# A recommendation tower: fp32 products put together in PE's slots, second layer in six slots instead of nine

## The chip, the cores and the metric

The kernel runs on one core of a Trainium2 chip. The metric is the device time of one execution in microseconds; lower is better. PE is TensorE (PEld its weight loads), DVE is VectorE, ACT is ScalarE, POOL is GpSimd, SP is SyncE.

## The reference

2048 samples, 39 embedding tables with rows of 16 numbers, a two-layer cross network (CIN) and a top network of three layers. All data are fp32.

```python
e = jnp.stack([tbl_f[ids[:, f]] for f in range(39)], axis=1)      # (2048, 39, 16)
# cross network, W0 (39*39, 128), W1 (39*128, 128)
X0 = Xi = e; res = []
for W in (W0, W1):
    z = jnp.einsum('bmd,bnd->bdmn', X0, Xi).reshape(B, D, -1)
    Xi = jnp.einsum('bdp,po->bod', z, W)
    res.append(Xi)
z = jnp.sum(jnp.concatenate(res, axis=1), axis=-1)                # (2048, 256)
h = jnp.concatenate([z, dense_ctx], axis=1)                       # (2048, 272)
h = jnp.maximum(h @ W_top1 + b_top1, 0.0)                         # 512
h = jnp.maximum(h @ W_top2 + b_top2, 0.0)                         # 256
y = h @ W_top3                                                    # (2048, 1)
```

## The kernel before, in words

The batch is cut into 16 tiles of 128 samples, a tile into 4 quarters of 32 samples. The first CIN layer needs all pairs of fields; a product of two fields comes from the square of their sum. The 768 pairs that PE handles this way are 6 fills of 128 pairs, so a tile has 24 fills (`STEP`) and the kernel 384 (`ALL`).

One fill on its way through the engines: PE sums the pairs (`sum_pairs`, L418, a product of 512 columns into one of three banks `zps`); ScalarE squares them twice, once rounded (L564, `zh`) and once in place (L565); VectorE takes the rounded part off (`low_square`, L749, `zl`); PE multiplies both parts with the weights (`layer1`, L430 to L432, with L427 once in a quarter). These four or five products are fp32r, as are the group sums below.

Behind a quarter's six fills its result x1 is turned: VectorE copies it (`copy_x1`, L754), PE turns it (`turn_x1`, L437, four fp32 transposes), ScalarE casts the high part (L614), VectorE makes the low part (`low_x1`, L759). With it PE makes four group sums (`sum_g`, L450 to L452), which VectorE copies to `gt` (`copy_g`, L769).

When all 16 groups of a tile are in `gt`, the network of that tile follows, in fp32: the second CIN layer (`layer2`, L463, 39 products of 128 columns, one for each field), ScalarE's copy of the result `r2` (L594), the first top layer (`top1`, L475 to L477, four chunks of three products, of which L477 is bf16; relu by ScalarE, L598), the second (`top2`, L486, eight products; relu L603), the third (`top3`, L494, two products) and ScalarE's copy of y (L609). An fp32 product appears as two rows (passes) in the trace.

A tile's input must be turned before its first fill: ScalarE and VectorE lay it out and split it (`lay_out`, `split_x`, L731 to L735), PE turns it in four parts (`turn_x`, L409, four transposes each, turns 0 to 3), VectorE copies each part to `x2t` (`copy_x2t`, L743). `turn_fills` says before which fills of the tile ahead the four turns stand: before 23, 24, 24, 24 for tiles 1 and 2, before 21, 22, 23, 24 for tile 3, before 19, 20, 22, 23 for tiles 4, 5 and 12 to 15, before 16, 18, 20, 22 for tiles 6 to 11 (24 is fill 0 of the next tile). Turns and pair sums share the three banks in the order in which they stand; each waits until the one three places ahead has been read. Fill 0 of a tile waits for all four copies as well.

The order of each engine is written out by one loop over s. An iteration is called a slot here, counted from 0 to 23 within a tile: at slot s PE sums fill s + 2 (with the turns that stand before it), runs `layer1` of fill s - 1, and then the parts that are due. `since(s, lag, every)` and `network(s, lag)` say what is due: `layer2` of a tile starts in slot 10 of the tile after it (`L2_FROM`) and has nine parts, one in each slot, `top1` in slots 20 and 21, `top2` in 23 and 24 (slot 0 of the next tile), `top3` in 26. ScalarE's and VectorE's loops run over the same s with lags of their own: the copy of r2 at 21 (`R2`), the relus at 24 and 27, the cast of x1 at every sixth iteration from 5 (`HIGH`: 5, 11, 17, 23), `low_x1` in the same ones, `copy_g` of the four groups at 7 to 10 of every six. Within an iteration ScalarE does the network's instructions first, then the cast, the laying out and the squares; VectorE does `copy_x1`, `copy_g`, `low_x1`, `split_x`, `copy_x2t` and `low_square`. The network of tile 14 (`HELD`) is put off by `HOLD` slots, so that PE has work beside the last tile's chain; it uses a bank of its own.

Of the kernel before, what the change touches and what calls it, by code (L numbers as in the profile page):

```python
# [12 lines left out]
P = 128  # L13
BATCH, FIELDS, D = 2048, 39, 16
# [7 lines left out]
FILLS = PAIRS // P  # L22
# [16 lines left out]
H1, H2 = 512, 256  # L39

PARTS = 3
TERMS = ((0, 0), (0, 1), (0, 2), (1, 0), (1, 1), (2, 0))
# [7 lines left out]

TURN, HIGH, LOW, SUM = 2, 5, 5, 5

L2_FROM, L2_SLOTS, TOP1, TOP2, TOP3 = 10, 9, 20, 23, 26
R2, H1_AT, H2_AT, Y_AT = 21, 24, 27, 29

HELD = TILES - 2
HOLD = 12
SLOTS = ALL + Y_AT + 1

TENS = (2, 10, 13, 16, 19, 22, 26, 32, 35, 37)  # L60
# [26 lines left out]
def dlrm_tower(nc, ids, ids_looked, pick, lanes, tens, eights, lane_ids, dense_t, tables, select, select_t, w0_first, w0_second, w1, w_top1, b_top1, w_top2, b_top2, w_top3, y):  # L87
    with ExitStack() as ctx:
        def sb(name, shape, dt=F32):
            return ctx.enter_context(nc.sbuf_tensor(name, shape, dt))  # L90
# [4 lines left out]
        def sem(name):  # L95
            return ctx.enter_context(nc.semaphore(name))
# [13 lines left out]
        gt = [sb(f"gt{u}", [P, MX, P]) for u in range(2)]  # L110
        r2 = sb("r2", [P, P])
        h1 = sb("h1", [P, H1 // P, P])
# [8 lines left out]
        wt1 = sb("wt1", [P, 2, H1])  # L121
        wt1c = sb("wt1c", [DK + PARTS, H1], BF16)
        wt2 = sb("wt2", [P, H1 // P, H2])
        wt3 = sb("wt3", [P, H2 // P, 1])
        b2_sb = sb("b2_sb", [P, H2 // P])
        dense = sb("dense", [DK + PARTS, BATCH], BF16)
# [45 lines left out]
        w1_in, top_in = sem("w1_in"), sem("top_in")  # L172
        pads_made = sem("pads_made")
        whole_in, parts_made, parts_left, parts_out = sem("whole_in"), sem("parts_made"), sem("parts_left"), sem("parts_out")
        terms_in, biases_in = sem("terms_in"), sem("biases_in")
# [11 lines left out]
        r2_summed, r2_copied = sem("r2_summed"), sem("r2_copied")  # L187
        h1_summed, h1_made = sem("h1_summed"), sem("h1_made")
        h2_summed, h2_made = sem("h2_summed"), sem("h2_made")
# [3 lines left out]
        def wait(eng, semaphore, value):  # L193

            if value > 0:
                eng.wait_ge(semaphore, value)
# [9 lines left out]
        def turns_before(s):  # L206

            t, n = divmod(s, STEP)
            behind = [(t, k) for k in range(TX) if n == 0 and t > 0 and turn_fills(t)[k] == STEP]
            return behind + [(t + 1, k) for k in range(TX) if t + 1 < TILES and turn_fills(t + 1)[k] == n]  # L210
# [47 lines left out]
        def since(s, lag, every):  # L258

            n, at = divmod(s - lag, every)  # L260
            return n - 1, at == 0 and 1 <= n <= ALL // every

        def network(s, lag):

            t, due = since(s, lag, STEP)
            if due and t != HELD:
                return t, True
            t, due = since(s, lag + HOLD, STEP)
            return t, due and t == HELD

        def top_bank(t):
            return zps[0] if t == HELD else mps
# [87 lines left out]
        def _(pe):  # L360
# [29 lines left out]
            for n in range(JOBS):  # L390
# [5 lines left out]
                if n == W0_JOB:  # L396
                    pe.wait_ge(w0_halved, 1)
                    pe.wait_ge(selt_in, 16)
                    for c in range(FILLS):
                        last = pe.matmul(mps[0:FIELDS, 0:CH], selt[:, c, :], w0[:, c, :], start=(c == 0), stop=(c == FILLS - 1))  # L400
# [33 lines left out]
            def turn_x1(i):  # L434
                pe.wait_ge(x1t_copied, i + 1)
                for a in range(GQ):
                    last = pe.transpose(x1ps[i % 2][:, a * CH:(a + 1) * CH],  # L437
                                        x1t[:, a, :, :].rearrange("n d e -> n (d e)"), ident[:])
                last.then_inc(x1_turned, 1)
# [14 lines left out]
            def layer2(t, n):  # L454
                if n == 0:
                    pe.wait_ge(w1_in, 16)
                    pe.wait_ge(g_copied, GROUPS * (t + 1))
                    if t - 1 == HELD:
                        pe.wait_ge(r2_copied, t)
                    else:  # L460
                        wait(pe, y_copied, t)
                for m in range(n * FIELDS // L2_SLOTS, (n + 1) * FIELDS // L2_SLOTS):
                    last = pe.matmul(mps[:, 0:P], w1_sb[:, m, :], gt[t % 2][:, m, :], start=(m == 0), stop=(m == FIELDS - 1))  # L463
                if n == L2_SLOTS - 1:
                    last.then_inc(r2_summed, 1)

            def top1(t, n):
                if n == 0:
                    pe.wait_ge(terms_in, 16 * 2 * len(TERMS))
                    pe.wait_ge(biases_in, 16 * PARTS)  # L470
                    pe.wait_ge(top_in, 16 * 4)
                    pe.wait_ge(r2_copied, t + 1)
                for k in (2 * n, 2 * n + 1):
                    cols = slice(k * P, (k + 1) * P)
                    pe.matmul(top_bank(t)[:, cols], wt1[:, 0, cols], gt[t % 2][:, FIELDS, :], start=True, stop=False)  # L475
                    pe.matmul(top_bank(t)[:, cols], wt1[:, 1, cols], r2[:], start=False, stop=False)  # L476
                    last = pe.matmul(top_bank(t)[:, cols], wt1c[:, cols], dense[:, t * P:(t + 1) * P], start=False, stop=True)  # L477
                if n == 1:
                    last.then_inc(h1_summed, 1)

            def top2(t, k):
                if k == 0:
                    pe.wait_ge(h1_made, t + 1)
                cols = slice(k * P, (k + 1) * P)
                for c in range(H1 // P):
                    last = pe.matmul(top_bank(t)[:, cols], wt2[:, c, cols], h1[:, c, :], start=(c == 0),  # L486
                                     stop=(c == H1 // P - 1))
                if k == H2 // P - 1:
                    last.then_inc(h2_summed, 1)

            def top3(t):
                pe.wait_ge(h2_made, (H2 // P) * (t + 1))
# [21 lines left out]
            for s in range(SLOTS):  # L514
                if s + AHEAD < ALL:
                    for t, k in turns_before(s + AHEAD):
                        turn_x(t, k)
                    sum_pairs(s + AHEAD)
                if 1 <= s <= ALL:
                    layer1(s - 1)  # L520
                i, due = since(s, TURN, FILLS)
                if due:
                    turn_x1(i)
                for a in range(GQ):
                    i, due = since(s, SUM + a, FILLS)
                    if due:
                        sum_g(i, a)
                for n in range(L2_SLOTS):
                    t, due = network(s, L2_FROM + n)
                    if due:  # L530
                        layer2(t, n)
                for n in range(2):
                    t, due = network(s, TOP1 + n)
                    if due:
                        top1(t, n)
                    t, due = network(s, TOP2 + n)
                    if due:
                        top2(t, n)
                t, due = network(s, TOP3)
                if due:  # L540
                    top3(t)
# [314 lines left out]
```

## Time and profile before

| | us |
|---|---|
| median of 3 runs | 832.0 (830.62 to 832.09) |
| the profiled execution | 831.61 |
| its span | 829.4 |
| PE busy | 800.1 (96%) |
| PEld busy | 703.2 (85%) |
| DVE busy | 546.9 (66%) |
| ACT busy | 522.5 (63%) |
| POOL busy | 543.2 (66%) |
| mean granted clock of TensorE | 0.996 |

Busy time counts an engine's instructions; waits and the issue of DMAs are not in it. The page's chain that ended last is PE for 93% of the span and DVE for 4%. A matmul's end is modelled, so the distance from one start to the next tells more than the duration of one. In the timeline an idle time stands in brackets behind the instruction that ended it, with the instruction that released it.

### The profile page before, as it was taken

How to read it: one execution, taken by the hardware profiler on the slowest of the kernel's cores; microseconds unless marked ns; L12 is line 12 of the kernel's file. 1: busy time of each engine (PE TensorE's matmuls, PEld its weight loads, DVE VectorE, ACT ScalarE, POOL GpSimd, SP SyncE). 2: the span in 40 equal slices, each digit the busy share in tenths (PEclk: the TensorE clock that was granted, in tenths of full speed). 3: DMA queues.
4: the chain of work that ended last, by engine and by line, in shares of the span. 5: the costliest groups of instructions: out<-in, count | busy, mean ns of one | idle time of the engine just before them, and what ended most of it. 6: DMA issues, size and time to landing. Idle time of an engine off the chain costs nothing.

```text
span 829.4 us, 13676 instructions
## 1 busy us (share of the span) xinstructions
PE 800.1 (96%) x4942; PEld 703.2 (85%) x4942; DVE 546.9 (66%) x1009; ACT 522.5 (63%) x1011; POOL 543.2 (66%) x570
## 2 busy tenths in 40 slices
PE   6879898989999999999999999999999999999998
PEld 4558697878988989898988989898898989898897
DVE  5868756656667676666757666666766676666840
ACT  6549655656666575756657575766657575765821
POOL 6777777777777777777777777777777777400000
PEclk9989999999999999999999999999999999999999
DMA  5732212121211212121212112121121212111000
GB/s 132 192 89 40 70 24 70 24 57 21 71 23 24 70 23 61 23 65 24 70 23 71 24 23 56 23 71 23 24 71 23 63 22 63 21 61 20 17 1 1
DMA packets 67005, 38.95 MB, mean 47 GB/s; under 512 B 50768, under 2 KB 63041, under 8 KB 66938
## 3 DMA queue, kind: packets, MB, share of 16 engines
q1 hardware_dynamic: 48890, 33.43, 15.0%
q0 software_dynamic: 18048, 4.66, 7.1%
q8 instruction: 39, 0.64, 0.3%
q14 instruction: 28, 0.23, 0.1%
HBM read 22.04 MB, written 15.99 MB: 46 GB/s over the span
## 4 chain that ended last, share of the span: by engine, by line
PE 93%; DVE 4%; issue 1%; DMA 1%; ACT 1%; SPq 0%; ACTq 0%; DVEq 0%
PE mps L463 17%; PE zps L418 11%; PE x1ps L430 11%; PE x1ps L431 11%; PE x1ps L432 11%; PE gps L452 5%; PE gps L450 5%; PE gps L451 5%; PE x1ps L437 3%; PE mps L486 3%; PE zps L409 3%; PE x1ps L427 2%; PE mps L475 2%; PE mps L476 2%; DVE gps L668 1%; PE gps L381 1%
## 5 line engine op out<-in xcount | busy, mean ns | idle before, releaser
L355 POOL DMA_INDIRECT emb<-tbl_dram,ids_all x564 | 542.6, 962 | 172.9 <-issue 171.7
L564 ACT ACTIVATE zh<-zps 128x512 fp32r<-128x512 f32 x384 | 229.4, 597 | 158.2 <-PE zps L418 156.7
L749 DVE TENSOR_TENSOR zl<-zps,zh 128x512 fp32r<-128x512 f32 x384 | 263.0, 685 | 56.1 <-ACT zps L565 53.7
L565 ACT ACTIVATE zps<-zps 128x512 f32<-128x512 f32 x384 | 229.0, 596 | 0.0
L769 DVE COPY gt<-gps 128x320 f32<-128x320 f32 x256 | 125.0, 489 | 147.3 <-PE gps L452 145.5
L418 PE MATMUL zps<-x2t,sel 80*128 80x512 f32 x384 | 170.3, 444 | 4.4 <-DVE x2t L743 3.8
L463 PE MATMUL mps<-gt,w_sb 128*128 128x128 f32 x1248 | 161.4, 275 | 0.0
L463 PEld LDWEIGHTS mps<-gt,w_sb 128*128 128x128 f32 x1248 | 156.6, 191 | 4.0 <-issue 0.2
L430 PE MATMUL x1ps<-zh,w0h 128*128 128x512 f32 x384 | 152.6, 397 | 0.0
L431 PE MATMUL x1ps<-zh,w0l 128*128 128x512 f32 x384 | 151.9, 396 | 0.0
L432 PE MATMUL x1ps<-zl,w0h 128*128 128x512 f32 x384 | 150.4, 392 | 0.0
L431 PEld LDWEIGHTS x1ps<-zh,w0l 128*128 128x128 f32 x384 | 73.0, 190 | 16.7
L432 PEld LDWEIGHTS x1ps<-zl,w0h 128*128 128x128 f32 x384 | 72.3, 188 | 17.1
L418 PEld LDWEIGHTS zps<-x2t,sel 80*128 80x128 f32 x384 | 72.8, 190 | 14.3 <-DVE x2t L743 5.2
L450 PE MATMUL gps<-xdiag,x 128*128 128x320 f32 x256 | 84.8, 331 | 0.0
L452 PE MATMUL gps<-xdiag,x 128*128 128x320 f32 x256 | 79.7, 311 | 0.0
L451 PE MATMUL gps<-xdiag,x 128*128 128x320 f32 x256 | 79.6, 311 | 0.0
L430 PEld LDWEIGHTS x1ps<-zh,w0h 128*128 128x128 f32 x384 | 73.1, 190 | 5.7
L754 DVE COPY x1t<-x1ps 128x512 f32<-128x512 f32 x64 | 44.0, 688 | 34.4 <-PE x1ps L432 33.6
L614 ACT CAST x<-x1ps 128x512 fp32r<-128x512 f32 x64 | 37.4, 584 | 32.7 <-PE gps L452 32.7
L450 PEld LDWEIGHTS gps<-xdiag,x 128*128 128x128 f32 x256 | 48.2, 188 | 8.4
L451 PEld LDWEIGHTS gps<-xdiag,x 128*128 128x128 f32 x256 | 48.3, 189 | 8.0
(95 smaller groups left out, 732.6 us busy)
## 6 DMA issues: line engine op xcount, KB each, us to landing
xrows<-x SPq DMA_DIRECT2D x16, 960.0 KB, 3.8
xdiag<-xrows SPq DMA_DIRECT2D x256, 40.0 KB
emb<-tbl_dram,ids_all POOLq DMA_INDIRECT x564
wt<-w_top_dram SPq DMA_DIRECT2D x2, 512.0 KB
gt<-tens_dram SPq DMA_DIRECT2D x1, 781.2 KB
gt<-w_first_dram SPq DMA_DIRECT2D x1, 384.0 KB, 12.2
dense<-part_rows SPq DMA_DIRECT2D x6, 64.0 KB
gt<-w_second_dram SPq DMA_DIRECT2D x1, 320.0 KB
```

Of the source, the lines that this page charges most:

```text
L355: pool.indirect_dma_start(emb[u][:, f, :], None, tables[f], bass.IndirectOffsetOnAxis(ap=ids_all[:, t, f:f + 1], axis=0)).then_inc(emb_in[ ...
L418: pe.matmul(zps[n % ZBANKS][:], sel[:, c * P:(c + 1) * P], x2t[t % 2][0:XK, q, :, :].rearrange("k d b -> k (d b)"), start=True, stop=True) ...
L430: pe.matmul(out, w0h[:, c, :], zh[:, k, :], start=False, stop=False)
L431: pe.matmul(out, w0l[:, c, :], zh[:, k, :], start=False, stop=False)
L432: pe.matmul(out, w0h[:, c, :], zl[:, k, :], start=False, stop=(c == FILLS - 1)).then_inc(x1_summed, 1)
L450: pe.matmul(out, x1[:, 0, a, :], high, start=True, stop=False)
L451: pe.matmul(out, x1[:, 0, a, :], low, start=False, stop=False)
L463: last = pe.matmul(mps[:, 0:P], w1_sb[:, m, :], gt[t % 2][:, m, :], start=(m == 0), stop=(m == FIELDS - 1))
L564: act.activation(zh[:, s % ZRING, :], src, ACT.Square).then_inc(zh_made, 1)
L565: act.activation(src, src, ACT.Square).then_inc(zf_made, 1)
L749: dve.tensor_tensor(zl[:, s % ZRING, :], src, zh[:, s % ZRING, :], ALU.subtract).then_inc(zl_made, 1)
L769: dve.tensor_copy(gt[t % 2][:, :, g * GB:(g + 1) * GB], gps[a % 2][:, 0:GB * MX].rearrange("n (b m) -> n m b", b=GB)).then_inc(g_copied, 1)
```

## The change

The second layer has six parts of six or seven products instead of nine of four or five, in slots 10, 12, 14, 16, 18 and 20 (`L2_AT`). Each top layer is one part: `top1` in slot 22, `top2` in 24, `top3` in 26. In a slot the group sum now stands ahead of the turn of x1, so that the turn and the network's products follow each other. In `top1` the bf16 product of every second chunk is the first of its three instead of the last. ScalarE's copy of r2 goes from iteration 21 to 23, its first relu from 24 to 25; the second stays at 27. `HOLD` is 10 instead of 12.

```diff
--- before.py
+++ after.py
@@ -50,11 +50,11 @@
 
 TURN, HIGH, LOW, SUM = 2, 5, 5, 5
 
-L2_FROM, L2_SLOTS, TOP1, TOP2, TOP3 = 10, 9, 20, 23, 26
-R2, H1_AT, H2_AT, Y_AT = 21, 24, 27, 29
+L2_AT, TOP1, TOP2, TOP3 = (10, 12, 14, 16, 18, 20), 22, 24, 26
+R2, H1_AT, H2_AT, Y_AT = 23, 25, 27, 29
 
 HELD = TILES - 2
-HOLD = 12
+HOLD = 10
 SLOTS = ALL + Y_AT + 1
 
 TENS = (2, 10, 13, 16, 19, 22, 26, 32, 35, 37)
@@ -459,34 +459,36 @@
                         pe.wait_ge(r2_copied, t)
                     else:
                         wait(pe, y_copied, t)
-                for m in range(n * FIELDS // L2_SLOTS, (n + 1) * FIELDS // L2_SLOTS):
+                for m in range(n * FIELDS // len(L2_AT), (n + 1) * FIELDS // len(L2_AT)):
                     last = pe.matmul(mps[:, 0:P], w1_sb[:, m, :], gt[t % 2][:, m, :], start=(m == 0), stop=(m == FIELDS - 1))
-                if n == L2_SLOTS - 1:
+                if n == len(L2_AT) - 1:
                     last.then_inc(r2_summed, 1)
 
-            def top1(t, n):
-                if n == 0:
-                    pe.wait_ge(terms_in, 16 * 2 * len(TERMS))
-                    pe.wait_ge(biases_in, 16 * PARTS)
-                    pe.wait_ge(top_in, 16 * 4)
-                    pe.wait_ge(r2_copied, t + 1)
-                for k in (2 * n, 2 * n + 1):
+            def top1(t):
+
+                pe.wait_ge(terms_in, 16 * 2 * len(TERMS))
+                pe.wait_ge(biases_in, 16 * PARTS)
+                pe.wait_ge(top_in, 16 * 4)
+                pe.wait_ge(r2_copied, t + 1)
+                for k in range(H1 // P):
                     cols = slice(k * P, (k + 1) * P)
-                    pe.matmul(top_bank(t)[:, cols], wt1[:, 0, cols], gt[t % 2][:, FIELDS, :], start=True, stop=False)
-                    pe.matmul(top_bank(t)[:, cols], wt1[:, 1, cols], r2[:], start=False, stop=False)
-                    last = pe.matmul(top_bank(t)[:, cols], wt1c[:, cols], dense[:, t * P:(t + 1) * P], start=False, stop=True)
-                if n == 1:
-                    last.then_inc(h1_summed, 1)
-
-            def top2(t, k):
-                if k == 0:
-                    pe.wait_ge(h1_made, t + 1)
-                cols = slice(k * P, (k + 1) * P)
-                for c in range(H1 // P):
-                    last = pe.matmul(top_bank(t)[:, cols], wt2[:, c, cols], h1[:, c, :], start=(c == 0),
-                                     stop=(c == H1 // P - 1))
-                if k == H2 // P - 1:
-                    last.then_inc(h2_summed, 1)
+                    out = top_bank(t)[:, cols]
+                    if k % 2:
+                        pe.matmul(out, wt1c[:, cols], dense[:, t * P:(t + 1) * P], start=True, stop=False)
+                    pe.matmul(out, wt1[:, 0, cols], gt[t % 2][:, FIELDS, :], start=(k % 2 == 0), stop=False)
+                    last = pe.matmul(out, wt1[:, 1, cols], r2[:], start=False, stop=(k % 2 == 1))
+                    if k % 2 == 0:
+                        pe.matmul(out, wt1c[:, cols], dense[:, t * P:(t + 1) * P], start=False, stop=True)
+                last.then_inc(h1_summed, 1)
+
+            def top2(t):
+                pe.wait_ge(h1_made, t + 1)
+                for k in range(H2 // P):
+                    cols = slice(k * P, (k + 1) * P)
+                    for c in range(H1 // P):
+                        last = pe.matmul(top_bank(t)[:, cols], wt2[:, c, cols], h1[:, c, :], start=(c == 0),
+                                         stop=(c == H1 // P - 1))
+                last.then_inc(h2_summed, 1)
 
             def top3(t):
                 pe.wait_ge(h2_made, (H2 // P) * (t + 1))
@@ -518,24 +520,24 @@
                     sum_pairs(s + AHEAD)
                 if 1 <= s <= ALL:
                     layer1(s - 1)
-                i, due = since(s, TURN, FILLS)
-                if due:
-                    turn_x1(i)
                 for a in range(GQ):
                     i, due = since(s, SUM + a, FILLS)
                     if due:
                         sum_g(i, a)
-                for n in range(L2_SLOTS):
-                    t, due = network(s, L2_FROM + n)
+
+                i, due = since(s, TURN, FILLS)
+                if due:
+                    turn_x1(i)
+                for n, lag in enumerate(L2_AT):
+                    t, due = network(s, lag)
                     if due:
                         layer2(t, n)
-                for n in range(2):
-                    t, due = network(s, TOP1 + n)
-                    if due:
-                        top1(t, n)
-                    t, due = network(s, TOP2 + n)
-                    if due:
-                        top2(t, n)
+                t, due = network(s, TOP1)
+                if due:
+                    top1(t)
+                t, due = network(s, TOP2)
+                if due:
+                    top2(t)
                 t, due = network(s, TOP3)
                 if due:
                     top3(t)
```

First place: PE in tile 13, from turn 0 of tile 14 (L409) in slot 17 to the pair sums of fill 20 (L418) in slot 18. Before:

```order
L409 MATMUL zps<-ident,x 120x128 x4
L418 MATMUL zps<-x2t,sel 128x512
L430 MATMUL x1ps<-zh,w0h 128x512
L431 MATMUL x1ps<-zh,w0l 128x512
L432 MATMUL x1ps<-zl,w0h 128x512
L450 MATMUL gps<-xdiag,x 128x320
L451 MATMUL gps<-xdiag,x 128x320
L452 MATMUL gps<-xdiag,x 128x320
L463 MATMUL mps<-gt,w_sb 128x128 x4
L409 MATMUL zps<-ident,x 120x128 x4
L418 MATMUL zps<-x2t,sel 128x512
```

Now:

```order
L409 MATMUL zps<-ident,x 120x128 x4
L418 MATMUL zps<-x2t,sel 128x512
L430 MATMUL x1ps<-zh,w0h 128x512
L431 MATMUL x1ps<-zh,w0l 128x512
L432 MATMUL x1ps<-zl,w0h 128x512
L450 MATMUL gps<-xdiag,x 128x320
L451 MATMUL gps<-xdiag,x 128x320
L452 MATMUL gps<-xdiag,x 128x320
L409 MATMUL zps<-ident,x 120x128 x4
L418 MATMUL zps<-x2t,sel 128x512
```

The four second-layer products (L463) between slot 17's group sum and turn 1 are gone; the pair sums of fill 20, which use the bank of turn 0, follow the group sum with only the turn between.

Second place: PE in tile 13, from slot 20's turn of x1 (L437) or group sum (L450 to L452) on. Before (the other two chunks of L475 to L477 follow at the end of slot 21, and then fill 0 of tile 14):

```order
L437 MATMUL x1ps<-ident,x1t 128x128 x4
L450 MATMUL gps<-xdiag,x 128x320
L451 MATMUL gps<-xdiag,x 128x320
L452 MATMUL gps<-xdiag,x 128x320
L475 MATMUL mps<-gt,wt 128x128
L476 MATMUL mps<-r,wt 128x128
L477 MATMUL mps<-dense,wt1c 128x128
L475 MATMUL mps<-gt,wt 128x128
L476 MATMUL mps<-r,wt 128x128
L477 MATMUL mps<-dense,wt1c 128x128
L409 MATMUL zps<-ident,x 120x128 x4
L418 MATMUL zps<-x2t,sel 128x512
```

Now, up to the pair sums of fill 0 (the last row, slot 22):

```order
L450 MATMUL gps<-xdiag,x 128x320
L451 MATMUL gps<-xdiag,x 128x320
L452 MATMUL gps<-xdiag,x 128x320
L437 MATMUL x1ps<-ident,x1t 128x128 x4
L463 MATMUL mps<-gt,w_sb 128x128 x7
L409 MATMUL zps<-ident,x 120x128 x4
L418 MATMUL zps<-x2t,sel 128x512
L430 MATMUL x1ps<-zh,w0h 128x512
L431 MATMUL x1ps<-zh,w0l 128x512
L432 MATMUL x1ps<-zl,w0h 128x512
L418 MATMUL zps<-x2t,sel 128x512
```

The group sum has gone ahead of the turn of x1, seven second-layer products stand where half of the first top layer stood, and slot 21 has no products of the network.

Third place: ScalarE, tile 13. Before, from the copy of r2 (L594) on:

```order
L594 COPY r<-mps 128x128
L564 ACTIVATE zh<-zps 128x512
L565 ACTIVATE zps<-zps 128x512
L564 ACTIVATE zh<-zps 128x512
L565 ACTIVATE zps<-zps 128x512
L614 CAST x<-x1ps 128x512
L564 ACTIVATE zh<-zps 128x512
```

Now, from the squares of fill 22 on (the copy is L596, the cast of x1 L616, the squares L566 and L567):

```order
L566 ACTIVATE zh<-zps 128x512
L567 ACTIVATE zps<-zps 128x512
L596 COPY r<-mps 128x128
L616 CAST x<-x1ps 128x512
L566 ACTIVATE zh<-zps 128x512
L567 ACTIVATE zps<-zps 128x512
```

The copy has moved behind two more fills' squares and stands directly ahead of the cast of x1.

## Rows read from the trace of the kernel before

**Rows 1.** Page, part 1: busy us (share of the span) and instructions of each engine.

```profile
PE 800.1 (96%) x4942; PEld 703.2 (85%) x4942; DVE 546.9 (66%) x1009; ACT 522.5 (63%) x1011; POOL 543.2 (66%) x570
```

**Rows 2.** Waits of PE: who waited <- for whom: total us, times, longest us.

```profile
PE zps L409 <- DVE x L735: 5.1, 3, 2.4
...
PE zps L418 <- DVE x2t L743: 3.8, 4, 1.1
```

**Rows 3.** Timeline, PE: start us, duration us, operation; eight fp32 passes between fp32r products.

```profile
302.60 0.39 PE L418 MATMUL zps<-x2t,sel 80*128 80x512 f32 x1
302.83 0.40 PE L430 MATMUL x1ps<-zh,w0h 128*128 128x512 f32 x1
...
303.53 1.05 PE L463 MATMUL mps<-gt,w_sb 128*128 128x128 f32 x8
...
304.65 0.40 PE L430 MATMUL x1ps<-zh,w0h 128*128 128x512 f32 x1
```

**Rows 4.** Timeline, PE: the first two chunks of the top network's first layer.

```profile
706.71 0.38 PE L475 MATMUL mps<-gt,wt 128*128 128x128 f32 x2
...
707.21 0.44 PE L475 MATMUL mps<-gt,wt 128*128 128x128 f32 x2
```

**Rows 5.** Timeline, slots 17 and 18 of tile 13, PE and DVE.

```profile
698.94 1.05 PE L463 MATMUL mps<-gt,w_sb 128*128 128x128 f32 x8
699.14 0.49 DVE L769 COPY gt<-gps 128x320 f32<-128x320 f32 x1 [1.12 <-PE gps L452]
699.55 0.68 DVE L743 CAST x2t<-zps 120x512 fp32r<-120x512 f32 x1
...
699.83 0.60 PE L409 MATMUL zps<-ident,x 128*120 128x128 f32 x4
...
700.28 0.50 PE L418 MATMUL zps<-x2t,sel 80*128 80x512 f32 x1
```

**Rows 6.** Timeline, slots 18 to 22 of tile 13, PE, ACT and DVE.

```profile
701.76 1.28 PE L463 MATMUL mps<-gt,w_sb 128*128 128x128 f32 x10
...
703.08 0.27 ACT L594 COPY r<-mps 128x128 f32<-128x128 f32 x1 [1.17 <-PE mps L463]
...
703.31 0.60 ACT L564 ACTIVATE zh<-zps 128x512 fp32r<-128x512 f32 x1
...
706.96 0.59 ACT L614 CAST x<-x1ps 128x512 fp32r<-128x512 f32 x1 [0.53 <-PE gps L452]
...
707.77 0.60 PE L409 MATMUL zps<-ident,x 128*120 128x128 f32 x4
...
708.51 0.68 DVE L759 TENSOR_TENSOR x<-x1ps,x 128x512 fp32r<-128x512 f32 x1
...
709.11 0.68 DVE L743 CAST x2t<-zps 120x512 fp32r<-120x512 f32 x1
709.13 0.38 PE L475 MATMUL mps<-gt,wt 128*128 128x128 f32 x2
...
710.16 0.48 PE L418 MATMUL zps<-x2t,sel 80*128 80x512 f32 x1
```

**Rows 7.** Timeline, slots 12 to 14 of tile 5, PE and DVE.

```profile
306.61 0.48 PE L418 MATMUL zps<-x2t,sel 80*128 80x512 f32 x1
...
309.10 0.48 PE L418 MATMUL zps<-x2t,sel 80*128 80x512 f32 x1
...
310.97 0.69 DVE L749 TENSOR_TENSOR zl<-zps,zh 128x512 fp32r<-128x512 f32 x1 [0.23 <-ACT zps L565]
...
312.04 0.47 PE L418 MATMUL zps<-x2t,sel 80*128 80x512 f32 x1
```

**Rows 8.** Timeline, PE: fill 0's pair sums behind the last turn, tiles 2 and 3.

```profile
138.20 0.50 PE L418 MATMUL zps<-x2t,sel 80*128 80x512 f32 x1 [1.10 <-DVE x2t L743]
...
189.15 0.50 PE L418 MATMUL zps<-x2t,sel 80*128 80x512 f32 x1 [0.78 <-DVE x2t L743]
```

**Rows 9.** Busy time in a stretch where PE waits: PE, PEld, DVE, ACT, POOL, granted clock, DMA.

```profile
83.60:86.00 2.40, 0.06 (x1) 0.00 (x0) 2.27 (x4) 1.39 (x4) 2.06 (x2) 1.00 0.09 7
```

## The prediction

> **What bounds the kernel now.** I read the page's busy shares first, then PE's waits, then the timeline at the places where the order changes. PE is busy 96% of the span [rows 1], and behind the start-up its waits are few: 5.1 us in three waits for a tile's first turn (L409) and 3.8 us in four waits for the copies of turned tiles (L418 behind L743) [rows 2]. Nothing covers PE, so a microsecond of its work saved is one gained, and a wait put into its stream is one lost. The question is therefore twofold: what does a change of the product's kind cost, and what did the moved products hide?
>
> **What goes.** The number of products stays the same. Back from fp32 to fp32r there are 268 changes before and 178 after (counted in the order): 90 fewer. One costs next to nothing. From the first of eight fp32 passes to the second fp32r product behind them it is 304.65 - 303.53 = 1.12 us; eight passes at 0.111 and one fp32r step of 0.23 (302.60 to 302.83) make 1.12 [rows 3]. The price lies between 0.00 and 0.01; 90 times that is at most 0.9 us, and I take 0.6.
>
> The bf16 product (L477) does show a price. The first chunk of three products takes 0.50 us (706.71 to 707.21), the second, whose first product follows a bf16 one, 0.56 (707.21 to 707.77) [rows 4, 6]. So 0.06 is paid behind a bf16 product. The old order pays it four times in each of 16 tiles, less ten places where a turn follows (I take these as free), 54 in all; the new one, with the bf16 products in pairs, 32 times. 22 x 0.06 = 1.3 us. Of this and the above I take 1.8 us together. No row shows two bf16 products in a row: the second costs between 0.06, as now, and 0.11, an fp32 pass. I take 0.06, since in either order the load before it stands behind a product that starts on time; the other end takes 32 x 0.05 = 1.6 us of the gain back.
>
> Here the Trainium skill bears ("TensorE: Matmul & The Clock Gate", section "Weight-path perf modes"): a load of 128 weight columns is fast where the type isn't fp32. By it the second bf16 load hides behind the first product, which leaves the sum as it is; if it were not so, the 1.6 us would be lost. No run here shows a pair yet.
>
> **What the moved products hid.** Four second-layer products (eight passes) last 699.83 - 698.94 = 0.89 us [rows 5], so one is 0.223. The new table puts six or seven in slots 10, 12, ... 20 and none in the odd slots.
>
> *Slot 18, tiles 4, 5, 12 to 15.* The turns of these six tiles stand before fills 19, 20, 22 and 23. The pair sums of fill 20 take the bank of turn 0, so they wait for its copy (L743), and on VectorE this stands behind the copy of slot 17's group (L769), which had idled 1.12 us for PE's sum [rows 5]. The release is thus tied to the end of that sum: sum's end 698.94, copy of turn 0 over at 699.55 + 0.68 = 700.23, pair sums at 700.28. Between lie the four L463 products and the turn, and PE already arrives about 0.1 us early. Slot 17 has no products now: PE arrives 0.89 us sooner and the release doesn't move. 6 x 0.89 = 5.3 us. Queued behind the waiting pair sums is everything on PE.
>
> *Slot 22, the same six tiles.* Two moves meet. ScalarE's copy of r2 (L594) moves from iteration 21 to 23, where the order now shows it directly ahead of the cast of x1 (L614); and the last seven products, which it waits for, stand at the end of slot 20, behind the turn of x1. Call E the end of these. Ten passes from 701.76 would let the next product start at 702.87; the copy starts at 703.08, 0.21 later, and the next ScalarE instruction 0.23 after it [rows 6]. So the cast, which ran at 706.96, before slot 21 began at 707.77, starts at E + 0.44. It takes 0.59; about 0.1 later VectorE's low part (L759) starts, 0.60 after that (708.51 to 709.11) the copy of turn 3, which takes 0.68, and 0.05 later fill 0 of the next tile may be summed: E + 2.46. PE gets there at E + 1.36 (707.77 to 709.13, turn, pair sums and first layer), since slot 21 has no top products any more [rows 6]. Before there was no wait (709.79 against 710.16). New wait: 1.1 us, six times 6.6 us. Bounds for both places: 0 if something unseen delays PE there, 1.3 each if ScalarE must first finish a fill's squares (0.6 each).
>
> *Slot 14, tiles 6 to 11.* Fill 16's pair sums need the low part of fill 14. From the start of slot 12 it is over at 310.97 + 0.69 + 0.05 - 306.61 = 5.10 us. PE arrives at 312.04 - 306.61 = 5.43; slot 12 gains two products (+0.45), slot 13 loses four (-0.89): 4.99 [rows 7]. A wait of 0.11, six times 0.7 us.
>
> *Tiles 1 to 3.* Their turns already wait. The group's sum now stands before the turn of x1, so the copy and the split of x behind it come about 0.35 us sooner in tiles 1 and 2; more products lie before tile 2's first turn (gain 0.5) and tile 3's (0.2). But half of the first top layer (0.50 + 0.56 = 1.06 us) used to lie beside the chain of copies that fill 0 waits for, 1.10 us in tile 2 and 0.78 in tile 3 [rows 4, 8]; it comes behind them now, and the waits grow by about 0.8 and 0.9. Together +0.3, between -1 and +2.
>
> The tail keeps its chain: last sum, second layer, r2, three top layers. HOLD 10 in place of 12 keeps thirteen products between the last turn of x1 and its sum.
>
> Sum: 831.6 us (the profiled execution, 0.4 under the median of the three runs) - 1.8 + 5.3 + 6.6 + 0.7 + 0.3 = 842.7 us.
>
> **Rivals.**
> *The waits don't come (not slower).* Both big terms rest on releases tied to PE's own earlier product. If VectorE's copy in slot 18, or the low part in slot 22, ran about 0.9 and 1.1 us sooner relative to PE than I reckon, nothing would be lost there. For it: VectorE is busy only 66% and had idled 1.12 us before L769. Against it: that idling ends with PE's sum, so it moves with PE [rows 5]. The result is 842.7 - 5.3 - 6.6 = 830.8 us; the kernel isn't slower once less than 0.9 us of the 11.9 remains. Chance 0.09.
> *One of the two.* If only slot 22's wait is hidden, 836.1; if only slot 18's, 837.4. The one in slot 22 rests on five links, so it is the weaker. Chance 0.12.
> *More waits.* Bursts of 1.56 us and slots without any leave ScalarE with two squares (0.6 each) for a fill whose products on PE take 0.93. If each of the 14 networks met one more wait of 0.5 us in slots 11, 15 or 19: 842.7 + 7 = 849.7. Against it: in slots 3 and 4, where neither order has anything extra, PE doesn't wait now [rows 2]. Chance 0.06.
> *The clock falls.* In a stretch of 2.40 us in which PE was busy 0.06 us, the granted clock stayed 1.00, its upper level [rows 9]; the new waits are half as long. If it did fall behind each of twelve waits and slots 18 or 22, 2.3 us long, ran at half speed, the time would be 842.7 + 27 = 870. Chance 0.01. The same page of the Trainium skill has that as a second way to lose the clock, by small idle times between groups ("A second HAM failure mode: psum-queue depth-cycling"); the row speaks against it here.
>
> **How the numbers follow.** The forecast has 0.72, the rivals 0.09, 0.12, 0.06 and 0.01. The predicted time is 842.7. Its own range is 840 to 845; the one-wait cases reach to 836, so the range is 835.5 to 846.5 and leaves out the first, third and fourth rival. A measurement of this kernel tells 0.2% (1.7 us) from no change. The case without the waits, 830.8, lies at -0.1%: I give 0.04 to faster, 0.06 to the same (it takes a little from the case of one wait) and 0.90 to slower.
>
> **What would show it.** In the new profile PE's waits should hold a row L418 behind DVE's x2t copy with some sixteen waits in place of four, 14 to 17 us in place of 3.8, six near 1.0 us in slot 18 and six near 1.1 in slot 22. ScalarE's cast of x1 should start 0.23 us after the copy of r2 once in each tile. The three L409 waits should shrink to about 3.6 us. The top network's first layer should take about 2.1 us in one piece, against 1.06 twice. The prediction is wrong if PE's busy time falls by much more than 2 us (a change of kind costs more than rows 3 show), or if fills 20 and 0 start without a wait.

## The result and the profile after

The changed kernel takes 846.65 us in the median of six runs (844.76 to 848.35), the kernel before 831.66 in six runs beside it: a ratio of 1.0174, 95% interval 1.0158 to 1.019. That is 15.0 us more; 11.1 more were forecast. The measured time lies 0.15 us above the upper end of the stated range of 835.5 to 846.5, so at its edge (as the ratio 1.0174 on the 832.0 us of the three runs before the change it would be 846.5, the end itself). The profiled execution took 848.0 us, its span 845.8.

PE's line of the page (busy us, share of the span, instructions):

```profile
PE 808.3 (96%) x4942; PEld 709.2 (84%) x4942; DVE 547.0 (65%) x1009; ACT 520.7 (62%) x1011; POOL 544.4 (64%) x570
```

and PE's waits (who waited for whom: total us, times, longest us), which answer to [rows 2]; VectorE's and ScalarE's line numbers are two higher than before, and the first top layer is L477 to L481:

```profile
PE zps L418 <- DVE x2t L745: 13.6, 16, 1.7
...
PE zps L409 <- DVE x L737: 3.6, 3, 1.9
```

Sixteen waits for copies of turned tiles stand where four stood, 13.6 us in place of 3.8. The three waits for a first turn have shrunk from 5.1 to 3.6 us. PE still counts as 96% busy, and its busy time is 8.2 us longer for the same products: a record runs on to its modelled end, so that the profile calls only a part of a wait idle (0.79 of 0.96 us in slot 22 below), and products at a lower clock, of which more below, last longer. The waits below are therefore worked out from starts.

From here on a tile is named by its slots, from its slot 0 (the pair sums of its fill 2) to slot 0 of the next, and that distance is its length. The six tiles in which tiles 4, 5 and 12 to 15 are turned are thus 3, 4 and 11 to 14 ("the six tiles"); those in which 6 to 11 are turned are 5 to 10 ("the six middle tiles").

Slots 17 and 18 of tile 3, which answer to [rows 5] (the timeline: start us, duration us, operation; idle time before it in brackets):

```profile
228.38 0.60 PE L409 MATMUL zps<-ident,x 128*120 128x128 f32 x4
228.57 0.49 DVE L771 COPY gt<-gps 128x320 f32<-128x320 f32 x1 [1.31 <-PE gps L452]
...
228.98 0.68 DVE L745 CAST x2t<-zps 120x512 fp32r<-120x512 f32 x1
...
229.72 0.50 PE L418 MATMUL zps<-x2t,sel 80*128 80x512 f32 x1 [0.74 <-DVE x2t L745]
```

No second-layer product stands between slot 17's sum and the turn. PE has the turn done and waits until 229.66, when VectorE has copied turn 0, behind the copy of the group. With 0.36 us for a turn without a wait, 229.72 - 228.38 - 0.36 = 0.98 us are lost; in the kernel before it was 0.1.

Slots 20 to 22 of the same tile, which answer to [rows 6]:

```profile
236.40 1.73 PE L463 MATMUL mps<-gt,w_sb 128*128 128x128 f32 x14
...
237.96 0.60 PE L409 MATMUL zps<-ident,x 128*120 128x128 f32 x4
238.16 0.27 ACT L596 COPY r<-mps 128x128 f32<-128x128 f32 x1 [2.04 <-PE mps L463]
...
238.32 0.59 ACT L616 CAST x<-x1ps 128x512 fp32r<-128x512 f32 x1
...
238.94 0.69 DVE L761 TENSOR_TENSOR x<-x1ps,x 128x512 fp32r<-128x512 f32 x1 [1.10 <-ACT x L616]
239.10 0.40 PE L432 MATMUL x1ps<-zl,w0h 128*128 128x512 f32 x1
...
239.55 0.68 DVE L745 CAST x2t<-zps 120x512 fp32r<-120x512 f32 x1
...
240.29 0.50 PE L418 MATMUL zps<-x2t,sel 80*128 80x512 f32 x1 [0.79 <-DVE x2t L745]
...
240.63 0.40 PE L430 MATMUL x1ps<-zh,w0h 128*128 128x512 f32 x1
```

Here E, the end of the second layer, is 237.96. The copy of r2 (L596) runs at E + 0.20, the cast directly behind it at E + 0.36, the low part at E + 0.98, the copy of turn 3 at E + 1.59, and fill 0's pair sums at E + 2.33. PE had finished the first layer at 239.33, E + 1.37. The wait is 0.96 us, and the next product starts 0.34 us behind fill 0's (240.63), where one fp32r product follows another after 0.23 [rows 3]: 1.07 us are lost.

Slots 13 and 14 of tile 6, which answer to [rows 7]:

```profile
365.94 0.69 DVE L751 TENSOR_TENSOR zl<-zps,zh 128x512 fp32r<-128x512 f32 x1 [0.24 <-ACT zps L567]
...
366.14 0.60 PE L409 MATMUL zps<-ident,x 128*120 128x128 f32 x4
...
366.69 0.50 PE L418 MATMUL zps<-x2t,sel 80*128 80x512 f32 x1
...
367.02 0.40 PE L430 MATMUL x1ps<-zh,w0h 128*128 128x512 f32 x1
```

From the turn to the pair sums it is 0.55 us instead of 0.36: 0.19 us of wait, where the low part of fill 14 ends at 366.63; and the next product comes 0.33 later in place of 0.31 (as in slot 17 of tile 3, from the pair sums at 226.91 to the next product at 227.22), so 0.21 us are lost.

The first top layer, in one piece in slot 22:

```profile
241.33 0.39 PE L478 MATMUL mps<-gt,wt 128*128 128x128 f32 x2
...
241.78 0.22 PE L481 MATMUL mps<-dense,wt1c 99*128 99x128 bf16 x1
...
241.84 0.22 PE L477 MATMUL mps<-dense,wt1c 99*128 99x128 bf16 x1
...
241.89 0.44 PE L478 MATMUL mps<-gt,wt 128*128 128x128 f32 x2
...
242.39 0.39 PE L478 MATMUL mps<-gt,wt 128*128 128x128 f32 x2
```

Two bf16 products in a row take 0.06 us each (241.78 to 241.84 to 241.89), and the fp32 product behind the pair pays the extra 0.06 once, as forecast. The whole layer takes 2.1 us (241.33 to 243.4), as forecast too. Two of the signs named came out smaller: 13.6 us of waits where 14 to 17 were expected, and 0.16 us from the copy of r2 to the cast where 0.23 was.

One thing was not in the sum. Busy time in five stretches (us, then PE, PEld, DVE, ACT, POOL, the granted clock, DMA share, GB/s):

```profile
86.00:92.00 6.00, 4.51 (x20) 3.83 (x20) 5.25 (x9) 2.90 (x7) 4.48 (x6) 0.72 0.50 173
180.00:189.00 9.00, 6.88 (x47) 5.87 (x45) 5.57 (x10) 3.65 (x8) 6.87 (x8) 1.00 0.43 119
189.00:192.00 3.00, 2.66 (x12) 2.36 (x13) 0.97 (x2) 1.09 (x2) 2.08 (x4) 0.71 0.24 33
192.00:195.00 3.00, 3.00 (x18) 2.81 (x17) 0.00 (x0) 0.68 (x2) 2.39 (x3) 0.72 0.08 8
195.00:200.00 5.00, 5.00 (x34) 4.56 (x34) 2.68 (x5) 3.13 (x8) 3.78 (x5) 1.00 0.10 7
```

The clock, 1.00 in all of the old kernel's loop, averages 0.72, 0.71 and 0.72 in three of them: for a part of each it stood at its lower level of 1.2 GHz. The first is in tile 0, the other two are in the slot of tile 2 that holds the whole first top layer, just behind that tile's longest wait for a copy.

### The profile page after: what moved, and what is told of

Its sections match the earlier page's. It is cut to its first block, busy times and chain, and to the rows that moved or that the text cites. A ratio compares the mean times of both kernels' runs of the same rounds, so it can differ in the third digit from the quotient of the medians.

```text
span 845.8 us, 13676 instructions
## 1 busy us (share of the span) xinstructions
PE 808.3 (96%) x4942; PEld 709.2 (84%) x4942; DVE 547.0 (65%) x1009; ACT 520.7 (62%) x1011; POOL 544.4 (64%) x570
## 4 chain that ended last, share of the span: by engine, by line
PE 92%; DVE 5%; issue 1%; ACT 1%; DMA 1%; SPq 0%; ACTq 0%
PE mps L463 16%; PE zps L418 12%; PE x1ps L430 11%; PE x1ps L431 10%; PE x1ps L432 10%; PE gps L452 5%; PE gps L450 4%; PE gps L451 4%; PE x1ps L437 3%; PE mps L489 3%; PE zps L409 3%; PE mps L478 2%; PE x1ps L427 2%; DVE x2t L745 2%; PE mps L479 2%
## 5 line engine op out<-in xcount | busy, mean ns | idle before, releaser
L566 ACT ACTIVATE zh<-zps 128x512 fp32r<-128x512 f32 x384 | 229.4, 597 | 156.4 <-PE zps L418 155.7
L567 ACT ACTIVATE zps<-zps 128x512 f32<-128x512 f32 x384 | 228.8, 596 | 0.0
L418 PE MATMUL zps<-x2t,sel 80*128 80x512 f32 x384 | 169.2, 441 | 14.2 <-DVE x2t L745 13.6
L463 PE MATMUL mps<-gt,w_sb 128*128 128x128 f32 x1248 | 154.2, 275 | 0.0
L463 PEld LDWEIGHTS mps<-gt,w_sb 128*128 128x128 f32 x1248 | 149.8, 192 | 2.7 <-issue 0.2
L431 PE MATMUL x1ps<-zh,w0l 128*128 128x512 f32 x384 | 151.9, 396 | 0.0
L418 PEld LDWEIGHTS zps<-x2t,sel 80*128 80x128 f32 x384 | 72.7, 190 | 28.3 <-DVE x2t L745 19.2
L431 PEld LDWEIGHTS x1ps<-zh,w0l 128*128 128x128 f32 x384 | 73.2, 191 | 16.8
L452 PE MATMUL gps<-xdiag,x 128*128 128x320 f32 x256 | 80.0, 313 | 0.0
L451 PE MATMUL gps<-xdiag,x 128*128 128x320 f32 x256 | 79.5, 311 | 0.0
L450 PE MATMUL gps<-xdiag,x 128*128 128x320 f32 x256 | 79.5, 310 | 0.0
L761 DVE TENSOR_TENSOR x<-x1ps,x 128x512 fp32r<-128x512 f32 x64 | 44.2, 690 | 24.0 <-ACT x L616 24.0
L450 PEld LDWEIGHTS gps<-xdiag,x 128*128 128x128 f32 x256 | 48.1, 188 | 11.2
L616 ACT CAST x<-x1ps 128x512 fp32r<-128x512 f32 x64 | 37.5, 586 | 22.9 <-PE x1ps L437 22.8
```

The source lines that it names most:

```text
L418: pe.matmul(zps[n % ZBANKS][:], sel[:, c * P:(c + 1) * P], x2t[t % 2][0:XK, q, :, :].rearrange("k d b -> k (d b)"), start=True, stop=True) ...
L431: pe.matmul(out, w0l[:, c, :], zh[:, k, :], start=False, stop=False)
L450: pe.matmul(out, x1[:, 0, a, :], high, start=True, stop=False)
L451: pe.matmul(out, x1[:, 0, a, :], low, start=False, stop=False)
L566: act.activation(zh[:, s % ZRING, :], src, ACT.Square).then_inc(zh_made, 1)
L567: act.activation(src, src, ACT.Square).then_inc(zf_made, 1)
```

## The experiments

Theory: the change of order costs time by waits alone. Two of them, in slots 18 and 22 of six tiles, hang on the order of instructions on VectorE and ScalarE; what the grouping saves is near nothing. Rivals: larger bursts and whole top layers cost by themselves; a change of kind costs more than the distances between starts tell.

**1. Cast ahead of the copy of r2.** The changed kernel, ScalarE's loop:

```diff
-                t, due = network(s, R2)
-                if due:
-                    act.wait_ge(r2_summed, t + 1)
-                    act.copy(r2[:], mps[:, 0:P]).then_inc(r2_copied, 1)
...
                 i, due = since(s, HIGH, FILLS)
                 if due:
                     ...
+                t, due = network(s, R2)
+                if due:
+                    ...
```

> The changed kernel with one edit on ScalarE: within an iteration the copy of r2 comes behind the cast of x1 instead of ahead of it. Theory (two releases tied to ScalarE's and VectorE's order): the wait of fill 0's pair sums in slot 22, 0.96 us in each of six tiles, goes, the one in slot 18 stays; with a little gain in tiles 2 and 3 the time falls by 6 to 7.5 us against the changed kernel, to about 839.5 to 840.5. Rival (the loss is in the number or size of the bursts, or in ScalarE's squares): the wait stays or moves to the next fill and the time stays within 2 us of 846.6.

Measured: 837.65 us, ratio to the kernel before 1.0069 (1.0051 to 1.0087). PE's waits:

```profile
PE zps L418 <- DVE x2t L745: 8.8, 10, 1.4
```

Six waits and 4.8 us fewer. The time fell 9.0 us below the changed kernel's first median, more than the 6 to 7.5 expected. Six waits account for 5.6 us (each of the six tiles went from 49.32 to 48.39 us) and tile 2 for 2.0 (53.37 to 51.40), of which 0.4 is a shorter wait before fill 0 (1.36 instead of 1.72 us idle) and 1.6 the clock, which did not fall there.

**2. Copies of the turned tile ahead of the copies of group sums.** VectorE's loop:

```diff
+                if s < ALL:
+                    for t, k in turns_before(s):
+                        copy_x2t(t, k)
                 for a in range(GQ):
                     i, due = since(s, SUM + a + 2, FILLS)
                     if due:
                         copy_g(i, a)
...
                 if s < ALL:
-                    for t, k in turns_before(s):
-                        copy_x2t(t, k)
                     low_square(s)
```

(`low_x1` goes ahead of both, so that slot 22's chain keeps its length.)

> The changed kernel with one edit on VectorE: the copies of the turned tile come ahead of the copies of the group sums (still behind the low part of x1). Theory: the wait of fill 20's pair sums in slot 18, 0.99 us in each of six tiles, goes (5.9 us), the one in slot 22 stays at 0.96: about 840.5. Rival (the copy of turn 0 is late for another reason, such as ScalarE's squares): the wait in slot 18 stays.

Measured: 837.37 us, ratio 1.0081 (1.0059 to 1.0102).

```profile
PE zps L418 <- DVE x2t L745: 8.5, 9, 1.7
```

Seven waits fewer: slot 18's in six tiles and tile 2's in slot 20. The six tiles last 48.34 us instead of 49.32. Again the whole fell further, by 9.3 us, than the 6 expected; tile 2 gave 2.6 us (50.77), by the missing wait of 1.0 us and by the clock, which did not fall there, although the wait before fill 0 is as long as in the changed kernel:

```profile
186.14 0.50 PE L418 MATMUL zps<-x2t,sel 80*128 80x512 f32 x1 [1.72 <-DVE x2t L745]
```

What is gone is the idle time in slot 20, some 7 us ahead of it.

**3. Both.**

> Both edits together. Theory: the gains add up, 12 to 14 us less than the changed kernel: 833 to 835, so that the order of the products by itself costs what is left of the waits in slot 14 (1.1 us in six tiles together) and in tiles 1 to 3, less what fewer changes of kind give. The clock in the second half of tile 2, at 0.71 in two stretches of the changed kernel, should come back to 1.00 if the longer wait there (1.97 us) made it fall. Rival: the remaining distance to the kernel before is over 5 us, since larger bursts cost by themselves.

Measured: 831.59 us in ten runs, ratio 0.9995 (0.9978 to 1.0012).

```profile
PE zps L418 <- DVE x2t L745: 3.6, 3, 1.4
PE zps L409 <- DVE x L737: 3.6, 3, 1.9
```

Three waits of either kind are left, all before tile 3, and the loss is gone. The granted clock stays at 1.00 from the loop's start to its end, and tile 2 lasts 50.37 us. The order of the products on PE is the changed kernel's to the last instruction. So the rival, a remainder of over 5 us, falls. That larger parts and whole top layers cost nothing is not shown by it: this run has two better orders of copies than the kernel before, and experiment 8, nine parts with one of them, is 3.2 us faster. By the tiles' lengths the difference is 0.17 us in each of the six tiles, 0.2 in each of the six middle tiles (slot 14's wait, which neither edit takes away) and 0.8 in tile 15 and the tail. The whole came out 1.4 us below the 833 to 835 expected.

**4. Products spread.** In four of the six slots the first two second-layer products stand between the first layer's three:

```diff
                 pe.matmul(out, w0h[:, c, :], zh[:, k, :], start=False, stop=False)
+                between(0)
                 pe.matmul(out, w0l[:, c, :], zh[:, k, :], start=False, stop=False)
+                between(1)
                 pe.matmul(out, w0h[:, c, :], zl[:, k, :], start=False, stop=(c == FILLS - 1)).then_inc(x1_summed, 1)
```

> As the kernel with both edits, and in four of the six slots with second-layer products the first two of them stand between the three fp32r products of the first layer, one in each gap: some 116 more changes from fp32 back to fp32r, the same products in the same slots. Theory (a change costs 0.00 to 0.01 us): between 0 and 1.2 us more than with both edits. Rival (a change costs about 0.1 us, as the longer first fp32r record of 0.48 in place of 0.39 us suggests): 10 us or more above it.

Measured: 831.8 us in ten runs, ratio 0.9995 (0.9982 to 1.0007), the same as without it. PE in tile 5 (L431, L433 and L435 are the first layer here, L467 the second):

```profile
304.33 0.40 PE L431 MATMUL x1ps<-zh,w0h 128*128 128x512 f32 x1
304.57 0.38 PE L467 MATMUL mps<-gt,w_sb 128*128 128x128 f32 x2
304.71 0.48 PE L433 MATMUL x1ps<-zh,w0l 128*128 128x512 f32 x1
305.03 0.38 PE L467 MATMUL mps<-gt,w_sb 128*128 128x128 f32 x2
305.16 0.48 PE L435 MATMUL x1ps<-zl,w0h 128*128 128x512 f32 x1
```

From the first fp32 pass at 304.57 to the one of the next gap at 305.03 are 0.46 us, two passes at 0.111 and one fp32r step of 0.23: nothing is left for the changes of kind. Tiles 2 to 15 together last 0.1 us longer than in experiment 3, with 8 more changes back in each. Tiles 0 and 1 of this profile last 0.8 and 0.5 us longer: in tile 0 the granted clock was at its lower level for 3.4 us, and in tile 1 the wait for tile 2's first turn was 0.88 us instead of 0.41. The medians of ten runs each don't show it. A change costs below 0.01 us, and the rival with 0.1 us is out. In the same rows the fp32r product behind fp32 passes shows 0.48 us and one behind its own kind 0.40. That is the modelled end and no cost.

**5. The changed kernel again.**

> The changed kernel once more, unedited, for a second profile. Theory A (the part of the loss that the waits don't explain, about 2.5 us, is the clock): the granted clock falls again behind the long waits of tiles 1 to 3, in tile 2's slot 22 (1.97 us wait) at least, where a profile costs 1.6 us more. Theory B (the fall in the first profile was chance): no fall in tile 2, and the time of that execution is some 2 us shorter, near 844 to 845. The twelve waits of 0.96 and 0.99 us are there in either case.

Measured: 845.39 us, ratio 1.017 (1.015 to 1.019). Its profiled execution has the waits again (sixteen, 13.9 us), and the clock around tile 2's slot 22:

```profile
178.00:187.00 9.00, 6.54 (x45) 5.58 (x45) 5.86 (x10) 2.95 (x7) 6.84 (x8) 1.00 0.39 96
187.00:190.00 3.00, 3.00 (x14) 2.64 (x13) 0.69 (x1) 1.09 (x2) 2.39 (x3) 0.51 0.16 28
190.00:192.00 2.00, 2.00 (x15) 1.91 (x15) 0.00 (x0) 0.42 (x1) 1.39 (x3) 0.88 0.02 4
```

It fell again, in the same slot, and not in tile 0, where the first profile had shown it as well. Tile 2 lasts 53.34 us, as in the first (53.37). That is theory A; the time of this execution, 845.15 us, is nevertheless near what B named, because tile 0 kept its clock and the loop started earlier (below).

**6. Waits filled.** The changed kernel with products that nobody reads:

```diff
                     for t, k in turns_before(s + AHEAD):
                         turn_x(t, k)
+                    if s == STEP - 2:
+                        keep_busy(3)
+                    if s in (2 * STEP - 2, 3 * STEP - 2):
+                        pe.wait_ge(r2_copied, s // STEP)
+                        keep_busy(5)
                     sum_pairs(s + AHEAD)
```

> The changed kernel with products that nobody reads put into the waits before fill 0 of tiles 1, 2 and 3 (three, five and five fp32r products of 512 columns, 0.7 and 1.1 us, in waits of about 1.0, 1.4 and 2.0 us). By the work alone nothing changes. Theory A (the clock falls because of these waits): the clock stays at 1.00 behind the start-up and the time is 1.5 to 3 us under the changed kernel's 846.6. Theory B: the clock falls as often as before, or never did, and the time is the same within 1 us.

Measured: 844.45 us, ratio 1.0159 (1.014 to 1.0179). The same stretches:

```profile
176.00:185.00 9.00, 8.17 (x52) 6.80 (x50) 5.44 (x10) 3.77 (x8) 6.87 (x8) 1.00 0.44 126
185.00:188.00 3.00, 2.52 (x18) 2.34 (x19) 1.11 (x2) 1.09 (x2) 2.17 (x3) 1.00 0.20 33
188.00:190.00 2.00, 2.00 (x15) 1.79 (x14) 0.00 (x0) 1.17 (x3) 1.61 (x2) 1.00 0.09 8
```

The clock stays at 1.00, and tile 2 lasts 51.77 us, 1.57 less than in experiment 5, with more products in it. This speaks for theory A in this tile: the clock fell because PE idled there, and cost 1.6 us. It rests on one profile with the waits filled against two without, and chance has a part in such falls: in tile 0, with the same wait of 1.93 us for the first turn, the clock fell in the first profile of the changed kernel and not in the second. The medians of 5 and 6 differ by 0.9 us and their intervals overlap, so that the run times alone don't tell the two apart.

**7. Slot 17 used.** The changed kernel with other slots:

```diff
-L2_AT, TOP1, TOP2, TOP3 = (10, 12, 14, 16, 18, 20), 22, 24, 26
-R2, H1_AT, H2_AT, Y_AT = 23, 25, 27, 29
+L2_AT, TOP1, TOP2, TOP3 = (10, 12, 14, 16, 17, 18), 20, 23, 26
+R2, H1_AT, H2_AT, Y_AT = 21, 24, 27, 29
...
-HOLD = 10
+HOLD = 12
```

> Six parts of the second layer as in the change, but in slots 10, 12, 14, 16, 17 and 18 instead of 10 to 20; the copy of r2 back at iteration 21, the first relu at 24, top layers whole at 20, 23 and 26, HOLD 12. Orders of ScalarE and VectorE within an iteration as in the change. Theory (the loss comes from which slots are empty, not from larger parts or whole top layers): both waits in the six tiles go, about 831.5 to 834. Rival (bursts of six and seven products and whole layers cost by themselves): over 838.

Measured: 829.9 us in ten runs, ratio 0.9978 (0.9967 to 0.9988): faster than the kernel before, by 0.2%.

```profile
PE zps L418 <- DVE x2t L745: 4.4, 4, 1.3
PE zps L409 <- DVE x L737: 2.9, 2, 1.9
```

That is also 1.6 us under the lower end of the 831.5 to 834 expected. Six parts and whole top layers are fine where slot 17 has products and the copy of r2 comes two iterations before the cast. The six tiles last 47.30 us, against 47.37 before and 49.32 with the change. Not all of the gain is from the slots: tile 15 and the tail, with `HOLD` at 12, take 1.1 us less than before, while the six middle tiles keep slot 14's wait (47.42 against 47.35 us). The edit moves parts, the copy of r2, a relu and `HOLD` together, so it doesn't tell their shares apart.

**8. Nine parts, with what the grouping does give.** The kernel before with the group sum ahead of the turn of x1, the bf16 products in pairs and the copies in the order of experiment 2.

> The kernel before with three edits: the group sum ahead of the turn of x1, the bf16 products in pairs (within the two halves of the first top layer), and VectorE's copies of turned tiles ahead of those of group sums. Nine parts and their slots as before. Theory: pairs give 0.06 x 22 to 32 = 1.3 to 1.9 us, the sum ahead of the turn 0.35 us each in tiles 1 and 2, the copies' order 0.1 in six tiles and up to 1 us in tile 3: 828.0 to 829.7. Rival (these are too small or given back in the waits of tiles 1 to 3): 831 to 832, no difference.

Measured: 828.41 us in twelve runs, ratio 0.9962 (0.995 to 0.9974). This is the fastest of all, 3.3 us under the kernel before.

```profile
PE zps L409 <- DVE x L739: 4.2, 3, 1.9
PE zps L418 <- DVE x2t L747: 3.0, 3, 1.1
```

The six middle tiles gain 0.07 to 0.08 us each, in the two slots of the first top layer; the six tiles gain 0.14, of which 0.1 is the wait in slot 18; tiles 0, 1 and 2 gain 0.45, 0.41 and 1.04, tile 15 and the tail 0.15.

## Why the prediction was right, and where it was short

Direction and mechanism came as forecast. Term by term (measured: experiment 5 against the kernel before, by the tiles' lengths; waits from the rows):

| step | forecast us | measured us |
|---|---|---|
| slot 18, six tiles | 6 x 0.89 | 6 x 0.89 (0.98 less the old 0.1) |
| slot 22, six tiles | 6 x 1.10 | 6 x 1.07 |
| slot 14, six tiles | 6 x 0.11 | 6 x 0.21 |
| changes of kind and pairs | -1.8 in 16 tiles | -0.07 a tile, -0.8 in these twelve |
| tiles 0 to 2, 15 and tail, without the clock | +0.3 | -0.1, their part of the saving in it |
| the clock in tile 2 | 0 | +1.6 |

*Slots 18 and 22.* Experiments 1 to 3 take the two releases away one by one, and together they remove the loss: the six tiles last 284.39 us with both, 284.24 before and 295.84 with the change. In slot 22 two errors cancel: the chain was 0.13 too long (E + 2.46 for E + 2.33: one half is the step to the cast, read from squares behind the copy at 703.08 and 703.31, where the cast follows after 0.16; the other the step from the cast to the low part, 0.62 for 0.69), and the late start of the second product behind an idle time (0.11) was not counted. With a tile's saving of 0.07 the terms make 0.89 + 1.07 - 0.07 = 1.89 us, and the six tiles last 1.92 to 1.96 us longer.

*Slot 14.* The release was computed right, but the loss is 0.21. Behind an idle time the pair sums start without the 0.08 by which an fp32r product behind fp32 passes is recorded early, and that I had in the arrival. 0.21 - 0.07 = 0.14, and the six middle tiles last 0.14 to 0.17 us longer.

*What goes.* The 0.6 us for changes of kind was too much: by experiment 4 it is about nothing, at 0.00 of the stated 0.00 to 0.01. Pairs gave 0.07 to 0.08 a tile (experiment 8), where 22 x 0.06 is 0.08 a tile too; so it is the first part of the term that was over-sized. The unknown second bf16 product costs 0.06, the end that was taken.

*Tiles 0 to 2, 15 and tail.* The small difference of the sums, +0.3 and -0.1, hides larger ones: tiles 0 and 1 gain 0.5 and 1.1 us, tile 2 loses 0.8 without the clock, and tile 15 with the tail, of which the prediction said that it keeps its chain, loses 0.7. Experiment 7, with `HOLD` at 12, doesn't lose this; which of its edits does it was not tested.

*The clock.* This is the step that failed. I gave it 0.01, because in [rows 9] the clock stayed at 1.00 through a wait of 2.40 us, and priced it for twelve places that never showed it. It came in tiles 0 and 2, where several waits lie close together: in the 9 us ahead of tile 2's fall PE was busy 6.88 us (6.54 in experiment 5), and no single idle time was longer than 1.72 us. So one long wait that keeps the clock doesn't rule out a fall where several stand close together. The Trainium skill ("TensorE: Matmul & The Clock Gate", section "A second HAM failure mode: psum-queue depth-cycling") says that small idle times between groups of products can lose the clock; both traces of the changed kernel agree in tile 2. Experiment 2 points the same way: there the 1.72 us before fill 0 stand without the idle time in slot 20, and the clock stays. What exactly decides is open, since tile 0's clock falls in one profile and not in another of the same kernel.

*What remains.* With the clock the measured terms of experiment 5 make about 14 us by the tiles, its span is 13.5 us longer and its median 13.6. The first series shows 15.0. Its profiled execution has 2.0 us more before the loop (fill 2's pair sums start at 59.45 against 57.47 us in experiment 5) and a fall of the clock in tile 0 worth 0.7 (35.39 against 34.66 us). The loop's start lies between 56.3 and 59.5 us in the profiles here, without a pattern by kernel, so one profile each doesn't settle a difference of 2 us. Why it varies was not studied.

## What to carry to other kernels

Before products are moved from one slot to another, ask for each slot that becomes empty which copy was hidden behind them, and what stands ahead of that copy on its engine. Here the same order of products is 15 us slower or equal, by where two short copies stand in ScalarE's and VectorE's streams; a wait that was never seen in the old profile was just covered. The nine small parts with the better order of copies were the fastest of all (828.41 us). And a saving should be priced from distances between starts before it is bought: changes between fp32 and fp32r cost nothing here.

## What the runs showed of the hardware

- Between fp32r and fp32 products no time is lost: 116 more changes back in experiment 4 give 831.8 against 831.59 us. Behind fp32 passes an fp32r product is recorded 0.08 us early (304.71 in experiment 4, where 304.57 + 2 x 0.111 is 304.79) and 0.08 longer (0.48 against 0.40).
- Behind an idle time of PE the second fp32r product starts 0.34 us after the first (240.29 to 240.63) instead of 0.23, so that each wait costs 0.1 more than its length.
- A bf16 product of 128 columns takes 0.06 us, also as the second of two; the fp32 product behind it takes 0.06 longer.
- The granted clock can fall in a stretch where no idle time is over 1.72 us. In tile 2's slot 22 it did in both profiles of the changed kernel, for 3.4 us each, and not in the one with products put into the wait (8.17 instead of 6.54 us busy in the 9 us ahead), nor in experiment 2, which has the wait of 1.72 us but not the one 7 us before it. In tile 0 it fell in one of the two profiles of the changed kernel.
